# x1 rounded, scaled and turned in two halves in the six middle chunks, with every engine's order written anew around it

## The chip, the cores and the metric

The kernel runs on one core of a Trainium2 chip. The time is that of one execution in device microseconds (us), taken on the chip. Names of engines: PE is TensorE (its matmuls; PEld its weight loads), DVE is VectorE, ACT is ScalarE, POOL is GpSimd, SP is SyncE, which here only issues transfers.

## The reference

One transformer block on x of 2 sequences of 2048 tokens of 256 numbers: linear attention with running sums over the tokens, a layer norm, a feed-forward net with both operands rounded to blocks of 32 that share an exponent, and a second layer norm.

```python
qkv = einsum('btc,ec->bte', x, Wqkv) + bqkv
q, k = elu(q * scale) + 1, elu(k * scale) + 1          # 16 heads of 16
kv, ksum = k * v, cumsum(k, axis=1)
y = q * cumsum(kv, axis=1) / clip(sum_over_head(q * ksum), 1e-3)
x1 = layernorm(x + einsum('btc,ec->bte', y, Wproj) + bproj)

def block_quant(v, bits=3):            # blocks of 32 along the last axis
    scale = exp2(floor(log2(max(abs(v)))) - bits)
    return round(v / scale) * scale

h = gelu(einsum(block_quant(x1), block_quant(w_fc)) + b_fc)       # 1024 wide
out = layernorm(x1 + einsum(block_quant(h), block_quant(w_proj)) + b_proj)
```

## The kernel before

The tokens are cut into 8 chunks of 512 (4 tiles of 128), taken from the two sequences in turn. Each engine has a program of its own, written out by hand: a start, then a function `step(s)` that is unrolled five times, then an end. The engines meet only at semaphores. One step handles three chunks at once: chunk s+2 goes through the projections, the running sums and the attention; chunk s+1 through the first norm, the rounding of x1, the up product and the rounding of h; chunk s through the down product and the second norm. Each engine runs its instructions in the order in which they are written, so an instruction that waits holds up all that stands behind it on the same engine.

What the change and the steps of the prediction touch:

- **The way of x1.** ACT writes x1 (`norm_1`, L541). DVE takes the largest magnitude of each block (`x_exponents`, L836), keeps its exponent (`x_exps`, L746) and makes the two powers from it (`x_powers`, L752 and L753). POOL multiplies x1 by one of them, which rounds it (`round_x`, L373). DVE multiplies by the other (`quantise_x`, L757, output `xq`). SP issues one DMA that turns all four tiles (`turn_xq`, L277, output `xqT`). PE's up products of a tile (`up`, L1240 with the bias rows, L1242 with the weights) wait for it.
- **The way of h.** After the up products ACT applies gelu (L532), DVE and POOL round a tile in the same way (`h_exponents` L872, `round_h` L388, `quantise_h` L757, output `hq`), SP turns each tile by a DMA of its own (`turn_hq`, L285, output `hT`, three slots), and PE forms the down product (`down`, L1250). DVE adds it to x1 (`residual_2`, L891).
- **The attention.** `project` (L1176) forms q, k or v for half of the channels; `feature` (L781), `multiply_kv` (L788), `sum_k` (L793) and `sum_kv` (L798) follow on DVE; PE sums q times ksum over the heads (`denominators`, L1187), and DVE clips and inverts them (`denominator`, L803 and L805).
- **SP's queue.** It holds all loads of x (`load`, L271), the turns, and the stores of the result (`store`, L289). In a step it issues: load, `turn_xq`, three turns of hq, the store of the chunk before, the fourth turn of hq.
- **The start.** DVE splits the biases of the up product into three bfloat16 parts (`split_biases`, L727 and L730); SP waits for that and copies them into rows (`load_bias_rows`, L267), and only then comes to `load(2)`. DVE and POOL also round the weights (`w_exponents` L765, `round_w` L398, `quantise_w` L757).
- **The last chunk.** Chunk 7 is already handled in halves before the change, and PE turns it instead of a DMA (`transpose_xq_half`, L1224). Chunk 0 is handled whole and turned by PE (`transpose_xq_first`, L1215).

Of the kernel before, what the change touches and what calls it, by code (L numbers as in the profile page):

```python
# [24 lines left out]
U32 = mybir.dt.uint32  # L25
U16 = mybir.dt.uint16
ALU = mybir.AluOpType
# [26 lines left out]
def block_kernel(nc, x, Wqkv, bqkv, Wproj, bproj, scale, w_fc, b_fc, w_pr, b_pr, out):  # L54
# [24 lines left out]
    with ExitStack() as ctx:  # L79
# [146 lines left out]
        s_xqT = sem("xqT_ready")  # L226
# [21 lines left out]
        STEPS = 5  # L248

        @block.sync  # L250
        def _(sp):
# [51 lines left out]
            turn_hq(0, 1)  # L303
            turn_hq(0, 2)
            turn_hq(0, 3)

            def step(s):
                n = s + 3
                load(n)
                n = s + 1  # L310
                turn_xq(n)
                turn_hq(n, 0)
                turn_hq(n, 1)
                turn_hq(n, 2)
                n = s
                store(n)
                n = s + 1
                turn_hq(n, 3)
# [4 lines left out]
            turn_xq(6)  # L323
# [3 lines left out]
            store(5)  # L327
# [6 lines left out]
        def _(pool):  # L334
# [29 lines left out]
            def add_bpr(n, b):  # L364
                if n == 0:
                    pool.wait_ge(s_bpr, 16)
                wait(pool, s_xround, n + (2 if n == CHUNKS - 1 else 1))
                nc.gpsimd.tensor_tensor(x1[:, b], x1[:, b], b_pr_all[:, :].unsqueeze(1).broadcast_to([P, TILES, C]), ALU.add).then_inc(s_x1b, 1)

            def round_tiles(done, b, ts):  # L370
# [5 lines left out]
                                        ALU.mult).then_inc(s_xround, 1)  # L376

            def round_x(n, b):
                round_tiles(n + 1, b, ALL)

            def round_x_half(n, b, g):
                round_tiles(n + g + 1, b, PAIR[g])
# [38 lines left out]
            add_bproj(0, 0)  # L421
            round_w(1)
            scale_shift_1(0)
            round_x(0, 0)
            q_times_ksum(1, 1, 0)
            q_times_ksum(1, 1, 1)
            q_times_kvsum(1, 1, 0)
            add_bpr(0, 0)
            add_bproj(1, 1)
            q_times_kvsum(1, 1, 1)  # L430
            round_h(0, 0)
# [4 lines left out]
            def step(s):  # L436
                n = s + 1
                scale_shift_1(n)
                n = s + 2
                add_bproj(n, n % 2)  # L440
                q_times_ksum(n, n % 2, 0)
                n = s + 1
                round_x(n, n % 2)
                n = s + 2
# [10 lines left out]
                round_h(n, 0)  # L455
                round_h(n, 1)
# [5 lines left out]

            scale_shift_1(6)
            add_bproj(7, 1)
            q_times_ksum(7, 1, 0)
            round_x(6, 0)
            q_times_ksum(7, 1, 1)
            add_bpr(6, 0)
            q_times_kvsum(7, 1, 0)
            scale_shift_2(5)  # L470
# [19 lines left out]
        def _(act):  # L490
# [67 lines left out]
            def copy_xqT_first(n):  # L558
                act.wait_ge(s_xqT_ps, 1)
                nc.scalar.copy(xqT[:, :, :, :].rearrange("p t c n -> p (t c n)").bitcast(U32), hbank[0][:, :].bitcast(U32)).then_inc(s_xqT, 16)  # L560

            def copy_xqT_half(n, g):
                act.wait_ge(s_xqT_ps, g + 2)
                nc.scalar.copy(xqT[:, 2 * g:2 * g + 2].rearrange("p t c n -> p (t c n)").bitcast(U32),
                               abank[g][:, 0:C].bitcast(U32)).then_inc(s_xqT, 16)
# [47 lines left out]
            activate(1, 1, 0, abank[0])  # L613
            activate(1, 1, 1, abank[1])
            norm_1(0, 0)
            copy_w_fcT(0)
# [3 lines left out]
            copy_xqT_first(0)  # L620
            copy_w_prT(1)
# [5 lines left out]
            copy_xT(2, 0, abank[0])  # L627
# [7 lines left out]
            def step(s):  # L635
# [7 lines left out]
                n = s + 3  # L643
                copy_xT(n, 0, abank[0])
# [6 lines left out]
                gelu(n, 1, 0)  # L651
                n = s + 3
                copy_xT(n, 1, abank[1])
                n = s + 1
                gelu(n, 1, 1)
# [7 lines left out]
                n = s + 3  # L663
                activate(n, 1, 0, abank[0])
# [3 lines left out]

            activate(7, 0, 0, abank[1])
# [9 lines left out]
            gelu(6, 2, 1)  # L679
            norm_2(5)  # L680
            gelu(6, 3, 0)
# [5 lines left out]
            gelu(7, 0, 1)  # L687
            copy_xqT_half(7, 1)
            gelu(7, 1, 0)
# [3 lines left out]
            norm_2(6)  # L693
            gelu(7, 3, 0)
            gelu(7, 3, 1)
            copy_hT(7, 0)
# [806 lines left out]
```

## Time and profile before

| what | us |
|---|---|
| median of 2 runs | 263.21 (262.78 and 263.64) |
| the profiled execution | 263.55 |
| its span, from the first instruction to the last | 261.4 |
| DVE busy | 232.8 (89% of the span) |
| PE busy | 231.6 (89%) |
| POOL busy | 182.3 (70%) |
| ACT busy | 151.8 (58%) |

The profiled execution lies 0.34 us above the median of the runs, and 2.15 us of it lie outside its span. The start and the end of the program lower the shares of the table; a step in the middle has to be looked at by itself. A time such as 98.42 is counted from the start of the span. Instructions that follow one another on DVE overlap in the trace by up to a tenth of a microsecond.

### The profile page before, as it was taken

The numbers are of one execution on the slowest core, as the hardware profiler recorded it, in microseconds if no ns is written. First come the engines' busy times: TensorE is split into PE (matmuls) and PEld (weight loads), VectorE is DVE, ScalarE is ACT, GpSimd is POOL, SyncE is SP. The second block draws the span as 40 slices with busy tenths as digits, with TensorE's granted clock in tenths as the row PEclk, the third lists the DMA queues.
The fourth block names the chain that finished last, engine by engine and source line by source line (L and its number), as shares of the span: only waits on it lengthen the run. The fifth ranks groups of instructions, "written<-read, shape, count | busy, mean of one in ns | idle before, by whom it ended". The sixth has DMA issues, their size and how long they took to land.

```text
span 261.4 us, 3692 instructions
## 1 busy us (share of the span) xinstructions
PE 231.6 (89%) x1140; PEld 139.4 (53%) x1140; DVE 232.8 (89%) x554; ACT 151.8 (58%) x246; POOL 182.3 (70%) x134
## 2 busy tenths in 40 slices
PE   7999979998999999999999998989999989748670
PEld 7545635674466456664476445744665446534250
DVE  1399799699999999999999999999999999997962
ACT  2573436847469465857485945855585755533823
POOL 1066665998677895978497859688588859767751
PEclk9998999999999999999999999999999999997998
DMA  5940020015420492038402671049204720280102
GB/s 157 369 159 3 0 81 0 1 26 97 120 40 3 82 241 44 0 68 186 111 1 40 159 145 21 0 94 229 43 0 76 166 43 1 40 201 3 52 28 80
DMA packets 48610, 20.95 MB, mean 80 GB/s; under 512 B 37840, under 2 KB 48336, under 8 KB 48592
## 3 DMA queue, kind: packets, MB, share of 16 engines
q1 hardware_dynamic: 47248, 20.46, 32.6%
q10 hardware_dynamic: 1344, 0.27, 0.5%
q8 instruction: 9, 0.15, 0.2%
q14 instruction: 9, 0.07, 0.1%
HBM read 7.61 MB, written 4.19 MB: 45 GB/s over the span
## 4 chain that ended last, share of the span: by engine, by line
DVE 57%; PE 17%; DMA 9%; issue 9%; POOL 3%; ACT 1%; SPq 1%; ACTq 0%; POOLq 0%; DVEq 0%
DVE vbank L872 13%; PE abank L1176 8%; DVE vbank L821 5%; DVE hq L757 5%; PE dbank L1250 4%; DMA hT<-hq 4%; DVE kvsum L798 4%; DMA h<-in_L_ffn_w_fc_dram 4%; DVE y L810 4%; DVE ksum L793 3%; DVE vbank L836 3%; DVE kv L788 2%; DVE qf L781 2%; DVE r L815 2%; DVE vbank L746 2%
## 5 line engine op out<-in xcount | busy, mean ns | idle before, releaser
L1176 PE MATMUL abank<-xT,WqkvT 128*128 128x512 f32 x176 | 84.5, 609 | 4.7 <-DVE kv L788 3.8
L388 POOL TENSOR_TENSOR h_round<-h,h_inv 128x1024 f16<-128x1024 f32 x32 | 60.6, 1902 | 15.8 <-DVE h_inv L752 14.5
L526 ACT ACTIVATE expz<-abank,zbias_neg 128x512 f32<-128x512 f32 x30 | 20.6, 687 | 51.3 <-PE abank L1176 51.3
L1176 PEld LDWEIGHTS abank<-xT,WqkvT 128*128 128x128 f32 x176 | 31.3, 192 | 33.3 <-issue 22.5
L532 ACT ACTIVATE h<-hbank 128x512 f32<-128x512 f32 x64 | 37.4, 597 | 13.6 <-PE hbank L1242 13.4
L1250 PE MATMUL dbank<-w_prT,hT 128*128 128x256 bf16 x256 | 34.1, 277 | 11.4 <-DMA hT<-hq 7.5
L1250 PEld LDWEIGHTS dbank<-w_prT,hT 128*128 128x128 bf16 x256 | 23.8, 99 | 32.2 <-DVE r L891 14.2
L872 DVE TENSOR_REDUCE vbank<-h 128x32 f32<-128x1024 f32 x32 | 38.9, 1214 | 0.6 <-ACT h L532 0.5
L1242 PE MATMUL hbank<-w_fcT,xqT 128*128 128x512 bf16 x128 | 38.1, 379 | 0.0
L345 POOL TENSOR_TENSOR qk<-qf,ksum 128x512 f32<-128x512 f32 x16 | 20.3, 1271 | 21.1 <-DVE qf L781 18.8
L1206 PE MATMUL bbank<-WprojT,y 128*128 128x256 f32 x128 | 29.9, 379 | 0.0
L1240 PE MATMUL hbank<-bias_rows,ones_k 128*128 128x512 bf16 x64 | 24.7, 385 | 2.8 <-DMA xqT<-xq 1.3
L1206 PEld LDWEIGHTS bbank<-WprojT,y 128*128 128x128 f32 x128 | 24.3, 190 | 4.9 <-issue 0.5
L354 POOL TENSOR_TENSOR rstd<-vareps,minus_half 128x4 f32<-128x4 f32 (+1 forms) x18 | 17.0, 943 | 10.9 <-DVE vareps L831 10.8
L349 POOL TENSOR_TENSOR num<-qf,kvsum 128x512 f32<-128x512 f32 x16 | 21.2, 1328 | 2.4 <-DVE kvsum L798 2.3
L821 DVE BATCH_NORM_STATS2 vbank<-r 128x6 f32<-128x256 f32 x64 | 22.7, 419 | 0.1
L757 DVE TENSOR_TENSOR hq<-h_round,vbank 128x1024 bf16<-128x1024 f16 x32 | 21.6, 676 | 0.1
L528 ACT ACTIVATE expz<-expz 128x512 f32<-128x512 f32 x32 | 20.2, 630 | 0.9
L373 POOL TENSOR_TENSOR x_round<-x,x_inv 128x1024 f16<-128x1024 f32 (+1 forms) x9 | 15.4, 1711 | 7.3 <-DVE x_inv L752 7.3
L793 DVE TENSOR_TENSOR_SCAN ksum<-vbank,ksum,kf 128x512 f32<-128x512 f32 x16 | 20.4, 1275 | 0.0
L798 DVE TENSOR_TENSOR_SCAN kvsum<-vbank,kvsum,kv 128x512 f32<-128x512 f32 x16 | 19.7, 1229 | 0.0
L362 POOL TENSOR_TENSOR x_sb<-x_sb,bproj_all 128x1024 f32<-128x1024 f32 x8 | 18.9, 2367 | 0.0
(100 smaller groups left out, 368.2 us busy)
## 6 DMA issues: line engine op xcount, KB each, us to landing
x_sb<-in_L_attn_x_dram SPq DMA_DIRECT2D x8, 512.0 KB, 4.2
out_dram<-o_sb SPq DMA_DIRECT2D x7, 512.0 KB, 3.4
h<-in_L_ffn_w_fc_dram SPq DMA_DIRECT2D x1, 1024.0 KB, 9.4
h<-in_L_ffn_w_proj_dram SPq DMA_DIRECT2D x1, 1024.0 KB, 10.8
Wqkv_sb<-in_L_attn_Wqkv_dram SPq DMA_DIRECT2D x3, 256.0 KB, 6.4
out_dram<-o_sb SPq DMA_DIRECT2D x4, 128.0 KB, 1.7
hT<-hq SPq DMA_TRANSPOSE x28, 3.1
Wproj_sb<-in_L_attn_Wproj_dram ACTq DMA_DIRECT2D x1, 256.0 KB, 6.8
```

The source lines that it names most:

```text
L388: nc.gpsimd.tensor_tensor(h_round[:, t % 2].rearrange("p (g j) -> p g j", j=BLOCK_K), h[:, t].rearrange("p (g j) -> p g j", j=BLOCK_K), h_ ...
L532: nc.scalar.activation(h[:, t, half * HALF:(half + 1) * HALF], hbank[half][:, :], ACT.Gelu).then_inc(s_h, 1)
L757: return nc.vector.tensor_tensor(dst.rearrange("p (g j o) -> p g j o", j=pairs, o=2), src.rearrange("p (g j o) -> p g j o", j=pairs, o=2), ...
L793: nc.vector.tensor_tensor_scan(ksum[:, b, c], one.broadcast_to([P, TOK]), kf[:, c], ksum[:, b, c, TOK - 1:TOK], ALU.mult, ALU.add).then_in ...
L798: nc.vector.tensor_tensor_scan(kvsum[:, b, c], one.broadcast_to([P, TOK]), kv[:, c], kvsum[:, b, c, TOK - 1:TOK], ALU.mult, ALU.add).then_ ...
L821: last = nc.vector.bn_stats(stats[:, t], r[:, t])
L872: nc.vector.tensor_reduce(h_amax[:, t], h[:, t].rearrange("p (g j) -> p g j", j=BLOCK_K), AX_X, ALU.max, apply_absolute_value=True).then_i ...
L1176: last = nc.tensor.matmul(ps[:, :], WqkvT[:, k, e * P:(e + 1) * P], xT[:, k], start=(k == 0), stop=(k == CC - 1))
L1206: last = nc.tensor.matmul(dst, y[:, c, t * P:(t + 1) * P], WprojT[:, c], start=(c == 0), stop=(c == CC - 1))
L1240: nc.tensor.matmul(hbank[half][:, :], ones_k[:, :], bias_rows[:, cols], start=True, stop=False)
L1242: last = nc.tensor.matmul(hbank[half][:, :], xqT[:, t, c], w_fcT[:, c, cols], start=False, stop=(c == CC - 1))
L1250: last = nc.tensor.matmul(down_ps, hT[:, slot, c], w_prT[:, c], start=(c == 0), stop=(c == HC - 1))
```

## The change

In chunks 1 to 6 `round_x`, `quantise_x` and `turn_xq` become two parts of two tiles each. The semaphores count in halves, and each half of `xqT` has a semaphore of its own: the up products of tiles 0 and 1 wait for the first half alone, those of tiles 2 and 3 for both. Chunks 0 and 7 are computed as before.

```diff
-        s_xqT = sem("xqT_ready")
+        s_xqT = [sem(f"xqT_ready{half}") for half in range(2)]
...
-            def turn_xq(n):
-
-                wait(sp, s_xq, n + 1)
+            def turn_xq_half(n, g):
+
+                wait(sp, s_xq, 2 * n + g + 1)
                 wait(sp, s_h_ps, 8 * n)
-                sp.dma_start_transpose(xqT[:, :, :, :].rearrange("p t c n -> p (t c) n"),
-                                       xq[:, :, :].rearrange("p t c -> p (t c)")).then_inc(s_xqT, 16)
+                sp.dma_start_transpose(xqT[:, 2 * g:2 * g + 2].rearrange("p t c n -> p (t c) n"),
+                                       xq[:, 2 * g:2 * g + 2].rearrange("p t c -> p (t c)")).then_inc(s_xqT[g], 16)
...
+            def round_x_part(n, b, g):
+                wait(pool, s_xq, 2 * n + g - 1)
+                round_tiles(n + 1, b, PAIR[g], 1)
...
+            def quantise_x_part(n, g):
+                quantise_tiles(2 * n + g + 1, n + 1, PAIR[g], 1)
...
-                wait(pe, s_xqT, 16 * n + (32 if n == CHUNKS - 1 and t >= 2 else 16))
+                wait(pe, s_xqT[0], 16 * n + 16)
+                if t >= 2:
+                    wait(pe, s_xqT[1], 16 * n)
...
-        STEPS = 5
+        STEPS = 4
```

With it the order of every engine is written anew, in the start, in the step (four times unrolled now; the fifth step is written out with an order of its own) and in the end. Beyond what the rows below show: POOL rounds both parts of x1 before it multiplies q by ksum, and adds the bias `b_proj` to x (`add_bproj`) one chunk earlier, behind the first `round_h` of a step (and ahead of the first of all); ACT copies the turned x later in the step; PE places both `project_out` of a step behind the last up product; DVE runs `w_exponents(1)` ahead of the first `attention_out`, and the second `sum_kv` of chunk 1 ahead of the wait for its denominators.

On DVE in the start, before the change, the biases are split (`b_part`, `b_rest`) ahead of the first look at a weight (`vbank<-h`, `w_exponents(0)`):

```order
L720 TENSOR_SCALAR zbias_neg<-zbias 128x4
L727 CAST b_part<-b_cols 128x8
L730 TENSOR_TENSOR b_rest<-b_cols,b_part 128x8
L727 CAST b_part<-b_rest 128x8
L730 TENSOR_TENSOR b_rest<-b_rest,b_part 128x8
L727 CAST b_part<-b_rest 128x8
L765 TENSOR_REDUCE vbank<-h 128x64
```

Now they are split between the second `quantise_w` (`hq<-h_round,w_pow`) and `x_exponents(0)` (`vbank<-x`):

```order
L805 TENSOR_TENSOR hq<-h_round,w_pow 128x2048
L775 CAST b_part<-b_cols 128x8
L778 TENSOR_TENSOR b_rest<-b_cols,b_part 128x8
L775 CAST b_part<-b_rest 128x8
L778 TENSOR_TENSOR b_rest<-b_rest,b_part 128x8
L775 CAST b_part<-b_rest 128x8
L884 TENSOR_REDUCE vbank<-x 128x32
```

So five small instructions have moved behind the rounding of both weights, and SP, whose queue still holds the copies of the bias rows ahead of `load(2)`, waits for them.

On PE at the end of the start, before: the turn of x1 of chunk 0 (`ident,xq`) comes first, then the turn of x of chunk 2 (`ident,x_sb`), then the first up product (`bias_rows`, `w_fcT`):

```order
L1274 MATMUL hbank<-ident,hq 128x128 x8
L1215 MATMUL hbank<-ident,xq 128x128 x8
L1166 MATMUL abank<-ident,x_sb 128x128 x4
L1240 MATMUL hbank<-bias_rows,ones_k 128x512
L1242 MATMUL hbank<-w_fcT,xqT 128x512 x2
```

And now:

```order
L1376 MATMUL hbank<-ident,hq 128x128 x8
L1266 MATMUL abank<-ident,x_sb 128x128 x4
L1315 MATMUL hbank<-ident,xq 128x128 x8
L1342 MATMUL hbank<-bias_rows,ones_k 128x512
L1344 MATMUL hbank<-w_fcT,xqT 128x512 x2
```

The turn of x of chunk 2, which needs what `load(2)` brings, stands ahead of the turn of x1 and of the first up product.

On SP in a step before (load of x, turn of x1, three turns of hq, a store, the fourth turn of hq):

```order
L271 DMA x_sb<-in_L_attn_x_dram 128x4x256
L277 DMA_TRANSPOSE xqT<-xq 128x8x128
L285 DMA_TRANSPOSE hT<-hq 128x8x128 x3
L289 DMA out_dram<-o_sb 128x4x256
L285 DMA_TRANSPOSE hT<-hq 128x8x128
```

Now, from the fourth step into the fifth, which is written out:

```order
L271 DMA x_sb<-in_L_attn_x_dram 128x4x256
L277 DMA_TRANSPOSE xqT<-xq 128x4x128 x2
L289 DMA out_dram<-o_sb 128x4x256
L285 DMA_TRANSPOSE hT<-hq 128x8x128
L271 DMA x_sb<-in_L_attn_x_dram 128x4x256
L285 DMA_TRANSPOSE hT<-hq 128x8x128 x3
```

The store has moved ahead of the first turn of hq in every step. In the fifth step alone `load(7)` stands ahead of the turn of tile 1, and the code there turns tile 3 ahead of tile 2.

On DVE in a step, from the look at x1 (`vbank<-x`) to the last `residual_2` (`r<-dbank,x`), before:

```order
L836 TENSOR_REDUCE vbank<-x 128x32
L746 TENSOR_SCALAR vbank<-vbank 128x32
L752 TENSOR_SCALAR x_inv<-vbank 128x32
L753 TENSOR_SCALAR vbank<-vbank 128x32
L788 SCALAR_TENSOR_TENSOR kv<-abank,bqkv_sb,kf 128x512
L891 TENSOR_TENSOR r<-dbank,x 128x256
L781 SCALAR_TENSOR_TENSOR kf<-abank,zbias,expz 128x512
L757 TENSOR_TENSOR xq<-x_round,vbank 128x1024
L793 SCALAR_TENSOR_TENSOR ksum<-vbank,ksum,kf 128x512
L891 TENSOR_TENSOR r<-dbank,x 128x256
```

And now:

```order
L884 TENSOR_REDUCE vbank<-x 128x32
L836 SCALAR_TENSOR_TENSOR kv<-abank,bqkv_sb,kf 128x512
L794 TENSOR_SCALAR vbank<-vbank 128x32
L800 TENSOR_SCALAR x_inv<-vbank 128x32
L801 TENSOR_SCALAR vbank<-vbank 128x32
L942 TENSOR_TENSOR r<-dbank,x 128x256
L829 SCALAR_TENSOR_TENSOR kf<-abank,zbias,expz 128x512
L805 TENSOR_TENSOR xq<-x_round,vbank 128x512
L841 SCALAR_TENSOR_TENSOR ksum<-vbank,ksum,kf 128x512
L805 TENSOR_TENSOR xq<-x_round,vbank 128x512
L942 TENSOR_TENSOR r<-dbank,x 128x256
```

The product for kv has moved ahead of the powers, and xq is written in two parts with a running sum between them.

## Rows read from the trace of the kernel before

**Rows 1.** Busy time by stretch: PE, PEld, DVE, ACT, POOL; clock, DMA share, GB/s.
```profile
93.64:121.54 27.90, 26.80 (x130) 15.99 (x128) 27.38 (x67) 18.25 (x30) 21.49 (x16) 1.00 0.37 86
149.43:178.31 28.88, 26.79 (x130) 16.08 (x128) 27.60 (x66) 18.51 (x31) 21.82 (x16) 1.00 0.41 86
```

**Rows 2.** DVE in order of time: start, us, line, operation [idle before].
```profile
98.42 0.69 DVE L757 TENSOR_TENSOR xq<-x_round,vbank 128x1024 bf16<-128x1024 f16 x1 [0.27 <-POOL x_round L373]
```

**Rows 3.** PE in a step, in order of time.
```profile
91.40 1.05 PE L1250 MATMUL dbank<-w_prT,hT 128*128 128x256 bf16 x8 [0.34 <-DVE r L891]
...
97.22 1.98 PE L1176 MATMUL abank<-xT,WqkvT 128*128 128x512 f32 x4 [0.46 <-DVE kv L788]
...
116.17 1.05 PE L1250 MATMUL dbank<-w_prT,hT 128*128 128x256 bf16 x8 [0.28 <-DMA hT<-hq]
```

**Rows 4.** Groups by shape: line, shape, count | busy, mean ns | idle before.
```profile
L373 POOL TENSOR_TENSOR x_round<-x,x_inv 128x512 f16<-128x512 f32 x2 | 2.1, 1042 | 1.9 <-DVE x_inv L752 1.9
...
L757 DVE TENSOR_TENSOR xq<-x_round,vbank 128x512 bf16<-128x512 f16 x2 | 0.8, 414 | 0.5 <-POOL x_round L373 0.5
```

**Rows 5.** SP's issues in a step, in order of time.
```profile
91.75 0.57 SPq L289 DMA_DIRECT2D out_dram<-o_sb  x1
92.62 1.55 SPq L285 DMA_TRANSPOSE hT<-hq  x1
```

**Rows 6.** Issues between 92 and 93.5 us: size, us from issue to landing.
```profile
out_dram<-o_sb SPq DMA_DIRECT2D x1, 512.0 KB, 3.4
hT<-hq SPq DMA_TRANSPOSE x1, 3.8
```

**Rows 7.** All issues of a kind on the page: us from issue to landing (median).
```profile
out_dram<-o_sb SPq DMA_DIRECT2D x4, 128.0 KB, 1.7
hT<-hq SPq DMA_TRANSPOSE x28, 3.1
...
bias_rows<-b_part SPq DMA_DIRECT2D x3, 2.0 KB, 7.0
```

**Rows 8.** DVE in the start, in order of time.
```profile
7.63 0.17 DVE L727 CAST b_part<-b_cols 128x8 bf16<-128x8 f32 x1
...
8.44 0.17 DVE L727 CAST b_part<-b_rest 128x8 bf16<-128x8 f32 x1
...
39.24 1.21 DVE L757 TENSOR_TENSOR hq<-h_round,w_pow 128x2048 bf16<-128x2048 f16 x1
...
48.86 0.23 DVE L803 TENSOR_SCALAR den<-bbank 128x64 f32<-128x64 f32 x1 [2.25 <-PE bbank L1187]
```

**Rows 9.** SP's issues in the start, in order of time.
```profile
9.15 2.44 SPq L267 DMA_DIRECT2D bias_rows<-b_part  x3
34.70 0.39 SPq L271 DMA_DIRECT2D x_sb<-in_L_attn_x_dram  x1
```

**Rows 10.** The issue between 34 and 36 us: size, us to landing.
```profile
x_sb<-in_L_attn_x_dram SPq DMA_DIRECT2D x1, 512.0 KB, 3.5
```

**Rows 11.** PE in the start, in order of time.
```profile
44.90 0.61 PE L1215 MATMUL hbank<-ident,xq 128*128 128x128 bf16 x8 [0.43 <-DVE xq L757]
45.34 0.61 PE L1166 MATMUL abank<-ident,x_sb 128*128 128x128 f32 x4
46.33 0.38 PE L1240 MATMUL hbank<-bias_rows,ones_k 128*128 128x512 bf16 x1 [0.38 <-ACT xqT L560]
```

**Rows 12.** The chain that ended last, near the end: start, us, what.
```profile
231.76 3.76 DMA hT<-hq
235.66 1.87 PE dbank L1250 x8
```

**Rows 13.** PE in the start, earlier, in order of time.
```profile
21.98 1.92 PE L1187 MATMUL bbank<-headmask,qk 128*128 128x8 f32 x16 [0.39 <-POOL qk L345]
23.76 3.56 PE L1176 MATMUL abank<-xT,WqkvT 128*128 128x512 f32 x4
```

**Rows 14.** Busy time by stretch, PE alone; then clock, DMA share, GB/s.
```profile
24.00:25.00 1.00, 1.00 (x2) 0.50 0.00 0
```

More of the change, by code:

```diff
@@ L317, in step @@
                 n = s + 1
-                turn_hq(n, 3)
+                turn_hq(n, 0)
             for s in range(STEPS):
                 step(s)
-            turn_xq(6)
+            load(7)
+            turn_hq(4, 1)
+            turn_hq(4, 3)
+            turn_hq(4, 2)
+            turn_xq_half(5, 0)
+            turn_xq_half(5, 1)
+            store(4)
+            turn_hq(5, 0)
+            turn_hq(5, 1)
+            turn_hq(5, 2)
+            turn_hq(5, 3)
+            turn_xq_half(6, 0)
+            turn_xq_half(6, 1)
+            store(5)
             turn_hq(6, 0)
@@ L999, in step @@
                 n = s + 1
[L1000 removed]
+                quantise_x_part(n, 0)
                 n = s + 2
                 sum_k(n, n % 2, 1)
+                n = s + 1
+                quantise_x_part(n, 1)
                 n = s
@@ L1032, in step @@
                 quantise_h(n, 0)
+                h_powers(n, 2)
                 n = s + 2
                 residual_1(n, n % 2, 0)
[L1035 to L1049 removed]
             for s in range(STEPS):
                 step(s)
+            h_exponents(4, 3)
+            h_exps(4, 3)
+            residual_1(5, 1, 1)
+            quantise_h(4, 1)
+            h_powers(4, 3)
+            stats_1(5)
+            quantise_h(4, 2)
+            mean_var_1(5)
+            residual_2(4, 0, 0)
+            quantise_h(4, 3)
+            feature(6, 1, 0, abank[0])
+            sum_k(6, 0, 0)
+            feature(6, 0, 0, abank[1])
+            residual_2(4, 0, 1)
+            x_exponents(5, 1)
+            x_exps(5)
+            x_powers(5)
+            multiply_kv(6, 0, abank[0])
+            residual_2(4, 0, 2)
+            quantise_x_part(5, 0)
+            feature(6, 1, 1, abank[1])
+            quantise_x_part(5, 1)
+            sum_k(6, 0, 1)
+            residual_2(4, 0, 3)
+            feature(6, 0, 1, abank[0])
+            stats_2(4)
+            sum_kv(6, 0, 0)
+            multiply_kv(6, 1, abank[1])
+            mean_var_2(4)
+            denominator(6)
+            sum_kv(6, 0, 1)
+            h_exponents(5, 0)
+            h_exps(5, 0)
+            attention_out(6, 0)
+            h_powers(5, 0)
+            attention_out(6, 1)
+            h_exponents(5, 1)
+            h_exps(5, 1)
+            h_exponents(5, 2)
+            quantise_h(5, 0)
+            h_exps(5, 2)
+            h_powers(5, 1)
+            h_powers(5, 2)
+            residual_1(6, 0, 0)
+            h_exponents(5, 3)
+            residual_1(6, 0, 1)
+            h_exps(5, 3)
+            quantise_h(5, 1)
+            h_powers(5, 3)
+            stats_1(6)
+            quantise_h(5, 2)
+            mean_var_1(6)
             residual_2(5, 1, 0)
```

295 lines of the change are left out of this document (178 added, 117 removed).

## Prediction

> **What bounds the kernel now.** I read the busy time by stretch first, then DVE, PE and SP in order of time through one step, then the start and the end, and last the chain that ended last. The step repeats every 27.90 us, and in it DVE is busy for 27.38 us and PE for 26.80 [rows 1]. ACT with 18.25 and POOL with 21.49 have room. So in the middle DVE is the limit with PE close behind it, and what a change can win there is DVE's idle time, not a shorter way for a single chunk. DVE's one printed wait in a step is 0.27 us in front of `quantise_x`, for POOL's `round_x` [rows 2]. PE waits at three places: 0.28 us for the turned first tile of hq, 0.34 us for `residual_2`, 0.46 us for the product kv [rows 3]. One of the steps took 28.88 us instead of 27.90 [rows 1]; a late landing does that once, and the sum has to say what becomes of it. The start is not periodic: DVE stands idle there for 2.25 us in front of the first `denominator` of chunk 1 [rows 8], which waits for PE, and PE's first up product begins at 46.33 us [rows 11]. The end is a chain: the turn of tile 3 of chunk 6 lands after 3.76 us, and its down product runs at 235.66 us [rows 12].
>
> The sum is made against the profiled execution's own 263.55 us.
>
> **The step: the halves.** POOL's rounding of 2 tiles takes 1.04 us [rows 4]. The rounding of all four at once was the last thing that DVE waited for [rows 2]. Now DVE needs only the first half when it comes to `quantise_x_part(n, 0)`, and the second half is ready while DVE runs `sum_k`. So the 0.27 us go. The price is one more instruction on DVE: two of 0.414 us [rows 4] in place of one of 0.69 [rows 2], 0.14 us more. The gain is 0.13 us by the rows. As bound on the other side I take 0.30: the product for kv has moved between two instructions that depend on each other, and it lets PE's projection start up to 0.46 us sooner [rows 3], which brings the last `feature` and `residual_2` forward a little. POOL's second part and the two products of q with ksum behind it are covered: POOL is idle for 6 us of the step. The second turn adds one issue on SP, with nothing behind it for several us.
>
> Does the earlier first half bring the up products forward? Little: PE comes to the first up product after the projections, and in a normal step it hardly waits for `xqT`. I cost it at nothing; the cover is PE's own queue of projections.
>
> **The step: the store ahead of the turn.** SP now issues the store of chunk s ahead of the turn of tile 0 of hq of chunk s+1. The store needs ACT's `norm_2`, which comes well ahead of that tile's hq, so the turn should not be held at SP; but it runs beside 512 KB. Before, the fourth turn stood there: issued 0.87 us behind the store (91.75 and 92.62 [rows 5]) it landed after 3.8 us [rows 6], while turns on the whole land after 3.1 [rows 7]. So the first turn will land 0.7 us later, and PE already waits for it (0.28 [rows 3]). What is queued behind it on PE is a projection, the second down product and two more projections. Of the 0.7 us PE's wait of 0.34 in front of the second down product takes up nearly half. The rest, 0.36, delays `residual_2` of tile 1 and the `feature` behind it on DVE; at best the 0.46 us for kv give it back later in the step. Cost on DVE: 0 to 0.36 us.
>
> Together a step changes by something between -0.30 and +0.23 us; I take -0.1, since PE's freed wait for kv should pay for most of the collision. Five steps: **-0.5 us** (-1.5 to +1.2).
>
> **The fifth step.** There `load(7)`, another 512 KB, is issued just ahead of the turn of tile 1, and tile 2 is turned behind tile 3, which is finished last. By the 3.8 against 3.1 the turn of tile 1 lands 0.7 us late, and that of tile 2 at least one issue (1.55 us [rows 5]) after tile 3's. PE's second down product of the step has 0.34 us to spare [rows 3], the third stands two projections later. DVE has `sum_k` written ahead of the waiting `residual_2` here, which covers more than a microsecond. **+0.6 us** (0.3 to 1.3).
>
> **The one longer step.** Its extra 0.98 us [rows 1] can come back or not. If it came through a late `xqT`, the halves take the edge off it, since `xqT` has now to be there in full only for tiles 2 and 3; if through a late `hT`, they don't. I take half of it away: **-0.5 us** (-1.0 to 0).
>
> **The start.** This is the largest term. The split of the biases took from 7.63 to 8.61 us [rows 8], while DVE had nothing else to do. Now it comes after the second `quantise_w`, which ends at 40.45 [rows 8] and moves little: the wait of DVE for PE that `w_exponents(1)` now fills is used up by POOL, which adds the bias to chunk 1 before it rounds the second weight. I put the start of the split 0.9 us earlier, at 39.5, and its end at 40.5. SP then issues three copies, 2.44 us [rows 9], and at about 42.9 us `load(2)`, which was issued at 34.70 before [rows 9]. A load of that size landed after 3.5 us [rows 10]: 46.4 us. Before, it had 7 us to spare; now PE's turn of x of chunk 2 waits for it, and that stands ahead of the turn of x1 and the first up product. From the start of that turn to the up product: 0.44 us for the turn of x (as from 44.90 to 45.34), then the way from 44.90 to 46.33 [rows 11], which held both turns and now holds one of them and ACT's copy, some 1.2. The first up product starts at 48.0 instead of 46.33, **+1.7 us**. It doesn't vanish behind DVE's idle 2.25 us: the denominators and the second half of the up product stand behind it on PE, and `h_exponents(0, 0)` needs both. What DVE gains there (the second `sum_kv` runs in the wait) it loses again, since the look at h comes from the same delayed up product. POOL's `add_bproj(2, 0)` ahead of the first `round_h` falls into the same gap.
>
> The bias rows themselves are wanted by the same up product. They landed 7.0 us after their issue [rows 7], but behind the loads of all weights. The nearest transfer with the queue to itself is a store of 128 KB, 1.7 us [rows 7]. With 1.7 they land at 44.6 and decide nothing; with 7.0 the last lands at 49.3 and the start costs 3.0 us in all. I take the value near 1.7, since the transfers are idle there. The Trainium skill (DMA: Bandwidth & Descriptors, Anatomy of one DMA) gives a small transfer a fixed 2.0 us; by that estimate the rows land at 44.9 us and the term stays 1.7, while by the row of 7.0 it would be 3.0. Bounds: 1.2 to 3.0.
>
> **The end.** In the tail the store of chunk 5 no longer stands ahead of the turn of tile 3 of chunk 6, whose landing is on the chain: 3.76 us [rows 12] against 3.1 [rows 7]. The rest of the chain keeps its order but for small pieces. **-0.6 us** (-1.0 to +0.3); next in line is the first half of x1 of chunk 7, about as late.
>
> **Sum.** 263.55 + 1.7 - 0.5 + 0.6 - 0.5 - 0.6 = 264.25, so I forecast 264.3 us, 1.1 above the median: for a measurement that tells 2% (5.3 us) no change. The change buys some tenths in each step, and the reordering that comes with it spends them once, in the start.
>
> **Rivals.**
>
> *The steps win in full.* Each of six steps gains 0.30, the longer step is gone (-1.0), the end gives 1.0, the start costs only 1.2 and the fifth step 0.3: 263.55 - 1.8 - 1.0 - 1.0 + 1.2 + 0.3 = 261.3. For it: PE's 0.46 us for kv go, and DVE has the time. Against it: the store beside the first turn, in every step. Chance 0.24.
>
> *PE's clock falls in the start.* The four products at 23.76 took 3.56 us at a granted clock of 0.50, the lower level, 1.2 GHz [rows 13, 14], behind a wait of 0.39 us and the narrow products of the denominators [rows 13]; four of the same shape take 1.98 at full clock [rows 3]. While PE waits for `load(2)` it is idle for some 3 us, and up products and denominators that follow are on the path. One such spell costs 1.6 us, so 265.9. Against it: in the steps waits of 0.28 to 0.46 [rows 3] leave the clock at 1.00 [rows 1]. Chance 0.15. The Trainium skill (TensorE: Matmul & The Clock Gate, What's actually happening) says that the throttled state is the default and that activity releases it; by that rule the time would be this rival's, and the trace agrees as far as the 0.50 of [rows 14] goes.
>
> *Slower: the first turn waits out the store.* If a turn behind a store doesn't share with it but comes after it, it lands 3.4 us [rows 6] later less the store's lead, for which 0.87 [rows 5] is the nearest, so 2.5 us. From about 0.8 us on (PE's 0.34 and 0.46) every microsecond goes to DVE: 1.7 us in each of six steps, 10.2 in place of the -0.5: 275.0. Against it: 3.8 in [rows 6] is the same case, and only 0.7 late. Chance 0.08.
>
> *The halves do nothing*, because the turn of a half lands as late as a whole one or `up` is gated by something else. The 0.13 of DVE and the start remain as they are, so 264.3 to 264.8, inside the forecast.
>
> **How the numbers follow.** The forecast has 0.53, the rivals 0.24, 0.15 and 0.08. The range 261.0 to 268.0 takes in the first two rivals and, upwards, the start with slow bias rows (+1.3) together with steps that lose; left out are the slow rival, gains beyond 261.0 and several bad ends at once. Faster by over 2% (under 257.9) would need gains that no row shows: 0.05. Slower by over 2% (over 268.5): the last rival and a part of the upper ends, 0.11. Within: 0.84.
>
> **What would show it.** In the profile after: `load(2)` issued near 43 us, the first up product near 48 us with PE idle in front of it; no wait of DVE in front of either part of `xq`; the first turn of hq landing after about 3.8 us with PE waiting 0.7 to 1 us for it; steps between 27.6 and 28.1 us; the fifth step some 0.6 longer; the turn of tile 3 of chunk 6 back at 3.1. I am wrong if the steps come out a full microsecond off either way, or if the start moves by less than 1 or by more than 3 us.

## The result and the profile after

The changed kernel takes 272.93 us (median of 11 executions, 269.6 to 275.38) beside 264.55 (median of 10) for the kernel before on the same chip: ratio 1.0316, 95% interval 1.027 to 1.0362. It is slower by 3.2%, where 264.3 us and no change were forecast. The executions of one kernel differ by some microseconds with the clock that PE was granted; the ratios leave the disturbed ones out, and where only one execution is then left, as in e5, there is none. The profiled execution took 273.41 us with a span of 271.6. The medians are 8.4 us apart, the two profiled spans 10.2, since the kernel before was profiled in one of its shorter executions (263.55) and the changed one in a longer one; the account below is of these two spans.

The first `residual_2` of a chunk marks the steps. Before it comes for chunk 0 at 62.69 us, for chunk 5 at 203.49, and the span ends at 261.4. After, the marks are 72.60, 212.72 and 271.6. So the start lost 9.91 us, the five steps won 0.68, and the rest lost 0.97.

**The steps.** Busy time by stretch in the kernel after (columns as in [rows 1]): a middle step, then the fifth.

```profile
100.67:128.40 27.73, 26.97 (x128) 15.95 (x128) 27.40 (x68) 17.65 (x29) 21.48 (x16) 1.00 0.37 86
184.00:212.72 28.72, 26.32 (x129) 16.09 (x128) 27.39 (x68) 18.23 (x30) 21.54 (x16) 1.00 0.35 74
```

The middle step is 0.17 us shorter than the 27.90 of [rows 1]; DVE has no printed wait in it, where [rows 2] had 0.27. The fifth is 0.99 longer than this middle step (0.84 longer than the fourth, which takes 27.88).

**The start.** DVE, from the exponents of the second weight to the first `attention_out` and to `residual_2` of chunk 0:

```profile
28.57 1.17 DVE L789 TENSOR_SCALAR w_inv<-w_pow 128x64 uint16<-128x64 uint16 x1
29.77 2.27 DVE L816 TENSOR_SCALAR w_pow<-w_pow 128x128 bf16<-128x128 bf16 x1
31.97 1.27 DVE L858 TENSOR_TENSOR y<-num,bbank 128x512 f32<-128x512 f32 x2
...
72.60 0.41 DVE L942 TENSOR_TENSOR r<-dbank,x 128x256 f32<-128x256 f32 x1
```

POOL in the same microseconds, the two `add_bproj` that now stand one behind the other:

```profile
27.34 4.66 POOL L373 TENSOR_TENSOR x_sb<-x_sb,bproj_all 128x1024 f32<-128x1024 f32 x2
```

Before, the same two short instructions of DVE took 0.19 and 0.20 us, with POOL idle from 29.73 to 32.02, when the second had begun:

```profile
31.74 0.19 DVE L741 TENSOR_SCALAR w_inv<-w_pow 128x64 uint16<-128x64 uint16 x1
31.97 0.20 DVE L768 TENSOR_SCALAR w_pow<-w_pow 128x128 bf16<-128x128 bf16 x1
```
```profile
27.36 2.37 POOL L362 TENSOR_TENSOR x_sb<-x_sb,bproj_all 128x1024 f32<-128x1024 f32 x1
32.02 3.63 POOL L398 TENSOR_TENSOR h_round<-h,w_inv 128x2048 f16<-128x2048 f32 x1 [2.29 <-DVE w_inv L741]
```

In the changed kernel the first ends at 29.74, as the first sum does (27.34 and half of 4.66 is 29.67), and the second at 32.04, as the second does (32.00). They show as busy time, not as a wait.

SP's issues, which answer to [rows 9]:

```profile
43.67 1.84 SPq L267 DMA_DIRECT2D bias_rows<-b_part  x3
45.56 0.59 SPq L271 DMA_DIRECT2D x_sb<-in_L_attn_x_dram  x1
```

Those issues, with size and us to landing, which answer to [rows 7, 10]:

```profile
x_sb<-in_L_attn_x_dram SPq DMA_DIRECT2D x1, 512.0 KB, 3.8
bias_rows<-b_part SPq DMA_DIRECT2D x3, 2.0 KB, 2.0
```

PE at the first up product, which answers to [rows 11], and its clock (busy time of PE, clock, DMA share, GB/s):

```profile
49.49 0.63 PE L1266 MATMUL abank<-ident,x_sb 128*128 128x128 f32 x4 [3.16 <-DMA x_sb<-in_L_attn_x_dram]
49.95 0.61 PE L1315 MATMUL hbank<-ident,xq 128*128 128x128 bf16 x8
51.39 0.53 PE L1342 MATMUL hbank<-bias_rows,ones_k 128*128 128x512 bf16 x1 [0.82 <-ACT xqT L592]
...
52.56 3.42 PE L1287 MATMUL bbank<-headmask,qk 128*128 128x8 f32 x16
```
```profile
46.00:49.00 3.00, 0.33 (x6) 1.00 0.61 175
51.00:61.00 10.00, 9.61 (x35) 0.52 0.01 2
```

PE waits 3.16 us for `load(2)`, and then works for ten microseconds at a granted clock of 0.52, near its lower level of 1.2 GHz; the denominators take 3.42 us, 1.85 before:

```profile
46.97 1.85 PE L1187 MATMUL bbank<-headmask,qk 128*128 128x8 f32 x16
```

**The end.** The chain that ended last, in order of time (start, us, what):

```profile
232.45 2.07 ACT o_sb L573 x4
234.54 0.38 SPq L289
235.02 4.07 DMA hT<-hq
239.13 1.87 PE dbank L1352 x8
```

ACT normalises chunk 5 for the store, SP issues the store and only then the turn of tile 0 of chunk 6, and PE waits 3.11 us for it. The turn of tile 3, 3.76 us in [rows 12], is back at 3.10 on the same chain.

### The profile page after: what moved, and what is told of

It reads as the page before. It is cut to its first block, busy times and chain, and to the rows that moved or that the text cites. A ratio compares the mean times of both kernels' runs of the same rounds, so it can differ in the third digit from the quotient of the medians.

```text
span 271.6 us, 3739 instructions
## 1 busy us (share of the span) xinstructions
PE 239.7 (88%) x1140; PEld 144.0 (53%) x1140; DVE 236.4 (87%) x560; ACT 151.2 (56%) x246; POOL 182.4 (67%) x140
## 4 chain that ended last, share of the span: by engine, by line
DVE 53%; PE 16%; DMA 12%; issue 9%; POOL 4%; ACT 3%; SPq 2%; ACTq 0%; POOLq 0%; DVEq 0%
DVE vbank L923 10%; DMA hT<-hq 5%; DVE hq L805 5%; DVE vbank L869 4%; DVE kvsum L846 4%; DVE ksum L841 4%; PE dbank L1352 4%; DMA h<-in_L_ffn_w_fc_dram 3%; PE abank L1276 3%; DVE kv L836 3%; DVE qf L829 3%; PE bbank L1287 3%; DVE r L863 2%; DVE y L858 2%; PE hbank L1344 2%
## 5 line engine op out<-in xcount | busy, mean ns | idle before, releaser
L1352 PE MATMUL dbank<-w_prT,hT 128*128 128x256 bf16 x256 | 35.4, 284 | 11.8 <-DMA hT<-hq 7.0
L1352 PEld LDWEIGHTS dbank<-w_prT,hT 128*128 128x128 bf16 x256 | 24.5, 101 | 32.7 <-DVE r L942 12.0
L1344 PE MATMUL hbank<-w_fcT,xqT 128*128 128x512 bf16 x128 | 40.0, 396 | 0.0
L384 POOL TENSOR_TENSOR x_round<-x,x_inv 128x512 f16<-128x512 f32 (+1 forms) x15 | 16.2, 1100 | 25.8 <-DVE x_inv L800 25.8
L1342 PE MATMUL hbank<-bias_rows,ones_k 128*128 128x512 bf16 x64 | 25.6, 400 | 2.1 <-ACT xqT L592 0.8
```

Source lines behind the costliest of these rows:

```text
L1342: nc.tensor.matmul(hbank[half][:, :], ones_k[:, :], bias_rows[:, cols], start=True, stop=False)
L1344: last = nc.tensor.matmul(hbank[half][:, :], xqT[:, t, c], w_fcT[:, c, cols], start=False, stop=(c == CC - 1))
L1352: last = nc.tensor.matmul(down_ps, hT[:, slot, c], w_prT[:, c], start=(c == 0), stop=(c == HC - 1))
```

## The experiments

The theory was: the steps do what was forecast, and the start costs the time, through DVE held beside POOL, the late load, and PE's clock. The main rival: the halves and the new order of the steps cost it. Each ratio is to the kernel before on the same chip. The table gives the profiled execution of each kernel, in us: begin of the first `attention_out`, of the products of the first up product with w_fcT, and of `residual_2` of chunk 0.

| kernel | attention_out | up product | residual_2 |
|---|---|---|---|
| before | 27.89 | 46.54 | 62.69 |
| after | 31.97 | 51.71 | 72.60 |
| e1, split early | 31.96 | 51.54 | 69.39 |
| e2, exponents from PSUM | 28.82 | 49.57 | 70.11 |
| e3, both | 28.94 | 47.83 | 64.11 |
| e4, start of before | 26.71 | 45.63 | 61.78 |
| e5, before with late split | 27.46 | 47.58 | 63.72 |
| e6, PE kept busy | 31.97 | 51.59 | 67.86 |
| e11, before, exponents first | 31.12 | 50.59 | 66.74 |
| e12, causes undone | 29.69 | 49.36 | 67.21 |

**e1, the split early.**
```diff
+            split_biases()
             w_exponents(0)
...
             quantise_w(1)
-            split_biases()
```


> The changed kernel with one thing undone: the split of the biases stands again at the top of DVE's work. Theory (the start costs it, in three parts: DVE's exponents of the second weight held up beside POOL's sums, +3.0 to 3.3 us; load(2) behind the late bias rows, +1.7; PE at the lower clock after its wait for that load, the rest of +9.9): load(2) is issued before 40 us, PE's wait of 3.16 us in front of the turn of x of chunk 2 is gone, the first up product begins near 49.7 us instead of 51.39, the second spell at a granted clock of 0.50 is gone or shorter, and residual_2 of chunk 0 comes at 66 to 68 us instead of 72.60; total 266.5 to 268.5 us. Rival A (the clock falls whatever the load does): residual_2 at 70.9, total near 271.2. Rival B (the halves and the order in the steps cost the time): start moves and the total stays above 271.

270.46 us (270.03 to 271.38), ratio 1.0275 (1.023 to 1.0319). `load(2)` was issued at 39.59 and PE's wait for it is gone, yet the up product came no sooner: the numbers of the theory missed. PE now lost its clock earlier, behind its wait for the held `attention_out` (PE in order of time; then busy time and clock by stretch):

```profile
33.38 5.35 PE L1306 MATMUL bbank<-WprojT,y 128*128 128x256 f32 x16 [3.33 <-DVE y L858]
```
```profile
33.00:37.00 4.00, 3.62 (x9) 0.57 0.00 0
```

It lost it once more from 53 to 57 us (0.60), behind waits of 0.94, 0.33 and 1.04. `residual_2` of chunk 0 comes 3.21 us sooner and not 4.6 or more: the late load is not the whole cause, and the held instructions and the clock remain.

**e2, the exponents read from PSUM.** `keep_exponents` masks in place in PSUM; the two short instructions then read from there and not from SBUF.
```diff
-                powers(w_amax[:, n], w_pow[:, n], w_inv[:, n], HC * XB, s_w_amax, s_w_exp, s_w_inv, n + 1)
-                dve.wait_ge(s_w_inv, n + 1)
-                nc.vector.tensor_scalar(w_pow[:, n], w_pow[:, n], PRODUCT_STEP, None, ALU.mult).then_inc(s_w_pow, 1)
+                keep_exponents(w_amax[:, n], s_w_amax, s_w_exp, n + 1)
+                top = w_amax[:, n].bitcast(U16).rearrange("p (g o) -> p g o", o=2)[:, :, 1:2]
+                dve.wait_ge(s_w_exp, n + 1)
+                nc.vector.tensor_scalar(w_inv[:, n].bitcast(U16), top[:, :, 0], -1.0, float(TO_GRID), ALU.mult, ALU.add).then_inc(s_w_inv, 1)
+                nc.vector.tensor_scalar(w_pow[:, n], top.bitcast(BF16).broadcast_to([P, HC * XB, 2]), PRODUCT_STEP, None,
+                                        ALU.mult).then_inc(s_w_pow, 1)
```


> The changed kernel, where DVE's three short instructions on the exponents of the weights read PSUM (the mask in place there, then grid and powers from it) instead of SBUF to SBUF; the orders of all engines and the split of the biases stay as changed. Theory (an instruction of DVE on 16-bit numbers from SBUF to SBUF waits for POOL's running sum): w_inv takes 0.2 us instead of 1.17 and w_pow 0.2 instead of 2.27, in the same place beside the two add_bproj of POOL, attention_out of chunk 0 begins near 29.0 us instead of 31.97, and about 3 us of the start go: total near 270, and the wait for load(2) stays. Rival (the place in DVE's order, or a queue behind the reduction, holds them, not POOL): both stay at 1.0 us or more and the total at 273.

270.66 us (268.41 to 274.49), ratio 1.0249 (1.0168 to 1.033). DVE, and POOL beside it:

```profile
28.42 0.22 DVE L817 TENSOR_SCALAR w_inv<-vbank 128x64 uint16<-128x64 uint16 x1
28.57 0.28 DVE L818 TENSOR_SCALAR w_pow<-vbank 128x128 bf16<-128x128 bf16 x1
28.82 1.28 DVE L861 TENSOR_TENSOR y<-num,bbank 128x512 f32<-128x512 f32 x2
```
```profile
27.25 4.67 POOL L373 TENSOR_TENSOR x_sb<-x_sb,bproj_all 128x1024 f32<-128x1024 f32 x2
```

Same place, same sums on POOL, and nothing is held: the theory holds, the rival falls. `attention_out` comes 3.15 us sooner. `residual_2` gains 2.49 of it: the wait for the load is still there (3.15 us), and PE works at 0.52 behind it, from 49 to 59 us.

**e3, both edits.**


> Both edits together (split of the biases at the top, exponents of the weights read from PSUM), everything else as changed. Theory: the first up product near 46.5 us, residual_2 of chunk 0 at 62.5 to 64.5 us (before 62.69), total 263 to 265.5 us, so within half a per cent of the kernel before. Rival A (another cause in the start, for instance the order of PE and ACT): residual_2 above 66 and total above 267.

267.86 us (263.97 to 268.34), ratio 1.0178 (1.0132 to 1.0224). The start is where it was expected, 64.11; against e2, which differs in the split alone, the up product is 1.74 us sooner and `residual_2` 6.00. The total missed by 2.4 us: in the fifth step PE waited for the turned tile 1 behind `load(7)`, and ran at 0.56 to 0.59 from 178 to 182 us.

```profile
178.12 1.79 PE L1355 MATMUL dbank<-w_prT,hT 128*128 128x256 bf16 x8 [2.74 <-DMA hT<-hq]
```

**e4, the start of before.** All that stands ahead of the steps, on five engines, in the order of before; `add_bproj(2, 0)` stands in the first step, and the steps and the end are as changed.


> The changed kernel with the whole start (all that stands ahead of the steps, on all five engines) in the order of before; the halves, the steps and the end as changed. Theory (steps gain 0.7 us in sum, the end loses 1.0): residual_2 of chunk 0 at 62.4 to 63.2 us, steps between 27.7 and 28.2 with one longer, total 263.3 to 264.3 beside a before of 263.5, ratio 0.998 to 1.004. Rival (the halves and their order in the steps are what costs): ratio above 1.01.

262.46 us (261.82 to 265.29, 10 executions), ratio 0.9954 (0.9911 to 0.9998). With the start back, the changed steps are not slower than before but a little faster. The rival falls, and the theory's total was 0.8 us too high.

**e5, the late split alone in the kernel before.** The move of e1 backwards.


> The kernel before with one thing of the change: the split of the biases moves behind the second quantise_w. Forecast on record for this alone: load(2) issued near 43 us, first up product near 48.0 us instead of 46.33, +1.7 us in all. Theory after the first runs: the same +1.7 at the first up product, and then PE runs the denominators and the up products of chunk 0 at a granted clock of 0.50, which adds 3 to 4.5 us more: residual_2 of chunk 0 at 67.5 to 69 us instead of 62.69, total 4.5 to 6.5 us over before. Rival (the clock falls only through the other order of PE in the start of the changed kernel): residual_2 at 64.4, total +1.7.

268.90 us (264.3 to 271.92, 4 executions). The profiled one, 264.30 us, shows the load late (issued at 43.07), the up product 1.04 us later and `residual_2` 1.03, at a granted clock of 0.983 over the whole. The other three had 0.940 to 0.959 and 268.66 to 271.92 us. So the late load by itself costs one microsecond here. The other three are longer than every execution of the kernel before on that chip (268.08 at most), at a lower mean clock; where in them it fell is not recorded, so that the load was the reason is likely and not shown. Theory and rival are both half right.

**e6, PE kept busy in its wait.**
```diff
             pe.wait_ge(s_f[0], 4)
+            for _ in range(20):
+                nc.tensor.transpose(dbank[:, 0:P], ident[:, :], ident[:, :])
             transpose_x(2, 0, 0, abank[0])
```


> The changed kernel with 20 turns of the identity on PE, results used by nobody, in front of the turn of x of chunk 2, that is in PE's wait of 3.16 us for load(2); by the 0.60 us of four turns they fill 2.9 us of it and delay nothing. Theory (the idle PE loses its clock): denominators and up products after the wait run at 1.00, the denominators take 1.85 us instead of 3.42, residual_2 of chunk 0 comes near 68.4 instead of 72.60, total 268 to 269.5 us. Rival (the clock falls because of the narrow products of the denominators, or with time, not for the wait): the same 3.42 and 272 to 273 us.

270.93 us (267.69 to 271.12), ratio 1.0264 (1.0176 to 1.0351). PE with the added turns in the wait, and its clock in the ten microseconds that had 0.52:

```profile
47.27 2.40 PE L1419 MATMUL dbank<-ident 128*128 128x128 f32 x20 [0.94 <-DVE qf L829]
49.51 0.60 PE L1266 MATMUL abank<-ident,x_sb 128*128 128x128 f32 x4
...
52.02 1.85 PE L1287 MATMUL bbank<-headmask,qk 128*128 128x8 f32 x16
```
```profile
51.00:61.00 10.00, 9.31 (x56) 1.00 0.01 2
```

The load is as late as ever and x of chunk 2 is turned at the same 49.51, but the clock stays, the denominators take 1.85 us, and `residual_2` comes 4.74 us sooner. That is the start that the theory gave, in one execution. By the medians the edit is worth 2 us and not 4, and its interval overlaps that of the changed kernel: the other four executions had a lower clock than the profiled one, 0.956 to 0.966 and not 0.972, and where in them it fell is not recorded.

**e7, x1 whole again, on e4.** One rounding, one product, one turn.
```diff
-                round_x_part(n, n % 2, 0)
-                round_x_part(n, n % 2, 1)
+                round_x(n, n % 2)
...
-                quantise_x_part(n, 0)
+                quantise_x(n)
```


> The kernel with the start of before (ratio 0.9954 to before) without the halves: in chunks 1 to 6 one rounding, one product at the place of the first part, one turn, as before; all orders else as changed. Forecast on record: a half spares DVE's wait for the rounding and costs 0.14 us of DVE's time, a gain of 0.13 to 0.30 a step. Theory: steps of 27.85 to 28.05 us instead of 27.72, total 0.8 to 1.8 us more than with the halves. Rival (the halves do nothing, the order of the rest makes the shorter steps): steps stay at 27.65 to 27.75.

270.68 us (269.44 to 271.93), ratio 1.0255 (1.0166 to 1.0345). Both ranges missed: a step at full clock takes 28.57 us. DVE waits for the whole rounding in the first four, for 1.00 to 1.04 us:

```profile
98.50 0.69 DVE L800 TENSOR_TENSOR xq<-x_round,vbank 128x1024 bf16<-128x1024 f16 x1 [1.00 <-POOL x_round L381]
```

In this order of DVE the halves are worth 0.85 us in a middle step. Most of that pays for the order itself, which costs 0.67 (28.57 beside 27.90); 0.17 is left against the kernel before. That the order costs this because it gives POOL less time is argued from the wait, 1.00 and not the 0.27 of [rows 2], and was not tried alone. Nor is the whole ratio the price of the halves: the third step took 31.89 us, with PE's clock at 0.50 from 133 to 139 us, and the fifth 29.75.

**e8, the store behind the third turn, on e4.**
```diff
                 turn_hq(n, 2)
+                if s > 0:
+                    store(n - 1)
                 turn_hq(n, 3)
...
-                n = s
-                store(n)
-                n = s + 1
                 turn_hq(n, 0)
...
             turn_hq(4, 3)
+            store(3)
             turn_hq(4, 2)
```


> The kernel with the start of before, where in the steps SP issues the store of the chunk behind the third turn of hq of the next one, as before, and not ahead of its first. Forecast on record: the store ahead of the first turn costs DVE 0 to 0.36 us a step. Theory: steps of 27.4 to 27.7 us instead of 27.72, the first turn lands 0.7 us sooner. Rival (PE's queue has room for the later landing): steps stay at 27.7, or get longer as the last turn now lands late.

264.19 us (262.68 to 269.01), ratio 1.0047 (0.9997 to 1.0097). The middle step is 27.72 as in e4: the rival is right, the store ahead of the first turn costs a step nothing. The profiled execution's loss against e4 sits in the fourth and fifth steps, 29.31 and 29.95 us beside 27.73 and 28.48. In the fourth PE waits 0.98 us for `xqT`, 0.31 in e4, and its clock is at 0.50 from 160 to 163 us; in the fifth `store(3)` came to stand between the turns that are written out there.

**e9, the fifth step like the others, on e4.**


> The kernel with the start of before and the halves, where the fifth step is no longer written out by itself but like the other four: load(7) behind the turns of hq, tile 2 turned ahead of tile 3, every engine in the order of the steps. Theory (the fifth step costs 0.8 us by the turns behind load(7)): the wait of 1.6 us of PE for the turned tile 1 is gone, the step takes 27.7 us instead of 28.48, total 0.7 us under the kernel with the start of before alone, ratio 0.990 to 0.995. Rival (the second wait only moves, to the end): step 27.7 and the same total.

261.23 us (259.9 to 264.47, 12 executions), ratio 0.9899 (0.986 to 0.9939): faster than both kernels. The fifth step takes 27.60 us, and PE's wait for tile 1 is gone. What that is worth in the whole time against e4 is not settled: the two intervals overlap, and the profiled execution, one of the longer ones, has a span of 261.4 beside 260.5.

**e10, and the store of chunk 5 behind the third turn of chunk 6.**


> The same, and in the end the store of chunk 5 is issued behind the third turn of chunk 6, as before, instead of ahead of its first. Theory (the store ahead of the turn costs the end 1.1 us, since PE has nothing else to do there than to wait for the turned tile 0): from residual_2 of chunk 5 to that of chunk 6 it takes 27.2 to 27.5 us instead of 28.5, total about 1 us under e9, ratio 0.985 to 0.992. Rival (the wait goes from the first to the fourth turn, as in the kernel before): the same total as e9.

261.67 us (261.07 to 265.3), ratio 0.9888 (0.9844 to 0.9933): not to be told from e9. The stretch to `residual_2` of chunk 6 went from 28.70 to 27.13 us, but PE's mean clock in it was 0.92 in e9 and 0.99 here, and its waits for turns only divided, 3.11 in e9 and 1.67 with 1.82 here:

```profile
228.67 1.38 PE L1270 MATMUL dbank<-w_prT,hT 128*128 128x256 bf16 x8 [3.11 <-DMA hT<-hq]
```
```profile
225.72 1.05 PE L1270 MATMUL dbank<-w_prT,hT 128*128 128x256 bf16 x8 [1.67 <-DMA hT<-hq]
228.59 1.87 PE L1270 MATMUL dbank<-w_prT,hT 128*128 128x256 bf16 x8 [1.82 <-DMA hT<-hq]
```

Whether the order of the store is worth anything stays open.

**e11, the exponents first, in the kernel before.**
```diff
+            w_exponents(1)
             attention_out(0, 0)
             attention_out(0, 1)
-            w_exponents(1)
```


> The kernel before with one thing of the change: DVE works out the exponents of the second weight ahead of attention_out of chunk 0 and not behind it; POOL's order stays, so one add_bproj runs beside it and not two. Theory (a 16-bit instruction of DVE from SBUF to SBUF waits until POOL's running instruction ends): w_inv begins near 28.6 us and takes 1.1 to 1.2, until add_bproj ends at 29.7; w_pow takes 0.2, because POOL begins its next instruction only after it; attention_out begins near 30.0 instead of 27.89, residual_2 of chunk 0 within 1.5 us of 62.69. Rival (these instructions are slow wherever they stand behind the reduction): w_pow takes 2.2 here too.

268.07 us (266.61 to 271.57), ratio 1.0109 (1.0051 to 1.0167). One sum of POOL beside it, and one instruction held:

```profile
29.81 1.17 DVE L741 TENSOR_SCALAR w_inv<-w_pow 128x64 uint16<-128x64 uint16 x1
31.01 0.20 DVE L768 TENSOR_SCALAR w_pow<-w_pow 128x128 bf16<-128x128 bf16 x1
```
```profile
28.58 2.35 POOL L362 TENSOR_TENSOR x_sb<-x_sb,bproj_all 128x1024 f32<-128x1024 f32 x1
31.06 3.63 POOL L398 TENSOR_TENSOR h_round<-h,w_inv 128x2048 f16<-128x2048 f32 x1
```

That was expected to the tenth, 1.2 us later than thought. `residual_2` missed, with 4.05 us and not 1.5: the profiled execution, the longest of five, lost the clock after PE's wait of 2.44 us.

**e12, the named causes undone.** e3, and the fifth step like the others; the changed start keeps its order.


> The changed kernel with the named causes undone and all other orders as changed, the start's too: split of the biases at the top, exponents of the weights read from PSUM, the fifth step like the other four. Theory: residual_2 of chunk 0 near 64.1 us, five steps of 27.7, the end as in the changed kernel (58.3 to 58.9 us), so a span near 261.5 and a time of 263 to 264, ratio 0.993 to 1.005 where the changed kernel has 1.0316. Rival (another part of the changed start costs several us in most executions): ratio above 1.01.

265.93 us (262.95 to 268.37, 12 executions), ratio 1.0028 (0.9975 to 1.008). The 3.2% are gone, by the ratio; the medians of all executions, 265.93 and 264.21, are 0.7% apart. The five steps take 138.88 us, 27.78 each. The median is above the forecast 263 to 264, and the profiled execution, 268.19 us, has the clock at 0.57 from 51 to 55 us behind waits of 0.95, 0.32 and 1.04: without the late load the clock can fall as well. A spell at 0.52 from 24 to 31 us, which the changed kernel has too (0.51), keeps `attention_out` waiting 0.78 us for PE here; there DVE, held until 31.97, shows no such wait.

## Why the prediction was wrong, point by point

**The step with the halves** was right in kind: no wait of DVE in front of `xq`, steps 0.17 us shorter where 0.1 was taken. The 0.13 by the rows was the net; e7 shows 0.85 for the halves and some 0.7 for the order.

**The store ahead of the first turn** was taken for 0 to 0.36 us. It costs 0 (e8): the turn, issued 1.43 us behind the store in the middle step and not 0.87, landed after 3.1 us, not 3.8, and PE does not wait for it in a middle step.

**The fifth step** was +0.6 (0.3 to 1.3). It is 0.99 longer than the middle step, and undoing it brought it from 28.48 in e4 to 27.60 in e9. **The one longer step**, -0.5, went altogether: its 28.60 in the list of steps from mark to mark became 27.88; which part of the change did that is not shown. Together the five steps were put at -0.4 and came to -0.68.

**The start** is the step that failed: +1.7 us, bounds 1.2 to 3.0, against 9.91. The term itself was well sized: `load(2)` late is worth 1.74 at the up product (e3 against e2), 1.04 alone in the kernel before (e5), and the bias rows landed after 2.0 us, so the row of 7.0 was rightly set aside. The Trainium skill (DMA: Bandwidth & Descriptors, Anatomy of one DMA) gives its fixed 2.0 us for transfers that GpSimd issues. These three were issued by SP, and the trace has the same number. Two things were missing. First, I let DVE's exponents run beside POOL's sums at their durations of before; they were held for 3.15 us (e2), and `load(2)` was issued at 45.56 and not at 42.9 (43.38 in e2). Second, the clock. The rival "PE's clock falls in the start" had a chance of 0.15 and 1.6 us, one short spell by the row of four products; keeping it up gave back 4.74 (e6), because the spell lies over the denominators and most of the up products of chunk 0.

At one mark, `residual_2` of chunk 0, the split early gives back 3.21 of the 9.91 us (e1), the exponents from PSUM 2.49 (e2), both together 8.49 (e3). The parts don't add: with either one left PE lost its clock on the way to the mark (e1, e2), in e3 it did not, and such spells come and go between executions. Of the 1.42 us by which e3 is still behind before, 1.05 are there at the first `attention_out`, ahead of which DVE now runs `w_exponents(1)`; that PE's order or ACT's copies make up the rest was not tried. Of the runs that undo parts of the start, only e3, e4 and e12 have a ratio clear of the changed kernel's interval; what e1, e2 and e6 give back is read from one profiled execution each.

The Trainium skill (SBUF — State Buffer, Who interferes with whom) has the rule that I didn't weigh: DVE and GpSimd share a pair of SBUF ports as an exclusive lock, held for a whole instruction, and a `tensor_scalar` can need it. The Trainium skill (VectorE: DVE Perf Modes, Mode 2×_2P) adds that the form that reads one tensor through both ports is for SBUF and not for PSUM. The trace agrees with both: 1.17 and 2.27 us from SBUF, 0.22 and 0.28 from PSUM, beside 4.66 and 4.67 us of POOL. The Trainium skill (TensorE: Matmul & The Clock Gate, What's actually happening) says that activity releases the throttle; e6 agrees, with 1.00 in place of 0.52.

**The end** was -0.6 and lost 0.97 in the profiled execution, all of it ahead of `residual_2` of chunk 6 (28.40 us from that of chunk 5, 27.24 before). Tile 3's turn came back at 3.1 as forecast and gave nothing: PE's wait for it is 1.29 us, 1.26 before. And I did not ask what the store, now ahead of the first turn, waits for itself: it is ACT's `norm_2` of chunk 5, the turn of tile 0 is queued behind that wait on SP, and PE waits 3.11 us for it. That this made the 0.97 is not shown. PE's waits for the turns of chunk 6 are 4.40 us in all, 4.90 before (1.89, 1.75 and 1.26), and e10 did not tell. With the same order of the end, what follows `residual_2` of chunk 5 took from 57.7 us (e8) to 60.3 (e12); it is 58.9 in the changed kernel and 57.9 before, so the loss is within the spread of executions.

**The other rivals.** The first turn that waits out the store in each step (275.0) did not happen; the time came near its own for other reasons. That the halves do nothing is refuted by e7, at 0.85 us in the middle step. The rival that the steps win in full, 261.3, has its time in e9, with the start of before, but not its way there: three of the five steps gain 0.16 or 0.17 us each and not 0.30, and the longer step gives 0.87.

## What to carry to other kernels

Before an instruction is moved, ask what runs on the other engines in its new place, not only what it waits for: a short 16-bit `tensor_scalar` of DVE from SBUF to SBUF, begun beside a long instruction of POOL, here lasted until that one ended, and the profile calls it busy. Price a new wait on PE also with what follows it at half clock, over all the work up to the clock's return, as one of two outcomes. And when a store or a load moves ahead of a turn in the same queue, ask what its own wait holds up.

## What the runs showed of the hardware

Neither the 16-bit numbers nor the place in the order held DVE, but the input in SBUF (e2). In the steps the same kind of instruction, reading PSUM, ran beside `add_bproj` in 0.18 us in the kernel after, as its 32 executions do on the mean:

```profile
121.49 0.18 DVE L800 TENSOR_SCALAR h_inv<-vbank 128x32 uint16<-128x32 uint16 x1
```
```profile
120.01 2.36 POOL L373 TENSOR_TENSOR x_sb<-x_sb,bproj_all 128x1024 f32<-128x1024 f32 x1
```

PE's clock fell to its lower level behind waits of 2.44 (e11), 2.74 (e3), 3.15 (e2), 3.16 (after) and 3.33 us (e1), for some three to ten microseconds. It also fell behind three waits of 0.94 or 0.95, 0.32 or 0.33 and 1.04 us in e1 and e12, where e3 stayed at 1.00 behind the same three. In the profiled execution of e5 two waits of 1.30 and 0.67 left it at 1.00, and e6 kept it through waits of 0.94 and 1.04 with work between them. So the length of the waits alone does not tell.

The early spell of [rows 14] comes and goes as well: from 24 us on the clock was at the lower level in the kernel before, in the changed one and in six others, and at 1.00 in e1, e4, e7, e8, e10 and e11. With the start of before it costs 0.85 us at `residual_2` of chunk 0 (62.63 in e9, 61.78 in e4 without it).
